# Two attention sub-blocks and a three-layer FFN on eight cores: four rotating banks for scores and transposes, a second buffer for weight sums, other first loads, and the last slice by row halves

**Trace summary.** The page is one execution under the profiler, slowest core; times in us unless marked ns, Lnnn a source line. Parts: engine busy times, 40 slices in busy tenths (PEclk is TensorE's granted clock), DMA queues, the critical chain, the costliest instruction groups (busy, mean ns, idle before and its releaser), DMA issues.

```text
span 4975.9 us, 101571 instructions; the slowest of 8 cores (4963.9 to 4975.9 us)
## 1 busy us (share of the span) xinstructions
PE 4786.8 (96%) x38018; PEld 3457.5 (69%) x38018; DVE 2246.6 (45%) x5099; ACT 1339.8 (27%) x3289; POOL 356.4 (7%) x643
## 2 busy tenths in 40 slices
PE   4999999999999999999999999999999999999997
PEld 3555558887455555688888874788647886488843
DVE  4244443333555444443334446654466545654434
ACT  2555541111788887711100001000010000100001
POOL 0011101111110000011100000000000000000000
PEclk8999999999999999999999999999999999999998
DMA  7465548787666434487755567675676657675564
GB/s 198 87 133 113 109 93 165 151 174 156 167 159 146 112 87 97 113 197 160 159 149 151 151 191 241 221 244 153 216 248 223 210 152 233 229 248 186 152 198 161
DMA packets 408831, 837.49 MB, mean 168 GB/s; under 512 B 36643, under 2 KB 130980, under 8 KB 387108
## 3 DMA queue, kind: packets, MB, share of 16 engines
q1 hardware_dynamic: 316340, 570.40, 37.5%
q0 software_dynamic: 92016, 260.61, 25.1%
HBM read 797.31 MB, written 171.97 MB: 195 GB/s over the span
## 4 chain that ended last, share of the span: by engine, by line
PE 89%; DVE 4%; DMA 4%; issue 1%; DVEq 1%; ACT 1%; another core or an unknown queue 0%; SPq 0%; ACTq 0%
PE pb L973 31%; PE pb L919 18%; PE pb L1010 15%; PE pb L875 15%; PE pb L794 5%; PE pb L833 4%; DMA w<-big 2%; DMA big<-x 1%; PE pb L847 1%; DVE tmp L1222 1%; PE pb L812 1%; ACT tmp L1503 0%; DMA ring<-w 0%; DVE bnx L1089 0%; DVEq L1221 0%
## 5 line engine op out<-in xcount | busy, mean ns | idle before, releaser
L973 PE MATMUL pb<-big,ring 128*128 128x256 bf16 x14336 | 1571.1, 273 | 12.8 <-DVE big L1128 6.0
L973 PEld LDWEIGHTS pb<-big,ring 128*128 128x128 fp8e4 x14336 | 1402.9, 98 | 181.6 <-issue 18.1
L1503 ACT ACTIVATE tmp<-pb,eb_sb 128x64 bf16<-128x64 f32 (+4 forms) x2720 | 994.0, 444 | 488.5 <-PE pb L833 242.3
L875 PE MATMUL pb<-big,ring 128*128 128x512 bf16 x3904 | 1015.7, 380 | 0.1
L919 PE MATMUL pb<-ring,big 128*128 128x256 bf16 x8192 | 909.4, 273 | 1.3 <-DVE big L1232 1.3
L919 PEld LDWEIGHTS pb<-ring,big 128*128 128x128 bf16 x8192 | 798.9, 98 | 95.5 <-issue 1.5
L1010 PE MATMUL pb<-ring,big 128*128 128x512 fp8e4 x3584 | 782.5, 379 | 4.7 <-DMA ring<-w 2.9
L1010 PEld LDWEIGHTS pb<-ring,big 128*128 128x128 bf16 x3584 | 348.3, 98 | 416.6 <-issue 6.8
L875 PEld LDWEIGHTS pb<-big,ring 128*128 128x128 bf16 x3904 | 377.4, 98 | 311.1 <-issue 3.4
L794 PEld LDWEIGHTS pb<-Vb,tmp 128*128 128x128 bf16 x4352 | 342.0, 98 | 325.6 <-issue 91.4
L794 PE MATMUL pb<-Vb,tmp 128*128 128x129 bf16 x4352 | 467.9, 220 | 50.9 <-DVE tmp L1222 35.4
(11 more groups left out here) (104 smaller groups left out, 2588.2 us busy)
## 6 DMA issues: line engine op xcount, KB each, us to landing
ring<-w SPq DMA_DIRECT2D x1344, 256.0 KB, 2.7
w<-big SPq DMA_DIRECT2D x96, 896.0 KB, 6.4
ring<-wo POOLq DMA_DIRECT2D x256, 256.0 KB, 5.8
ring<-wq POOLq DMA_DIRECT2D x248, 256.0 KB, 5.1
big<-k SPq DMA_DIRECT2D x96, 512.0 KB, 8.0
xf<-x SPq DMA_DIRECT2D x30, 1024.0 KB, 14.9
xf<-x1sp POOLq DMA_DIRECT2D x26, 1024.0 KB, 9.3
xf<-x POOLq DMA_DIRECT2D x24, 1024.0 KB, 8.7
```

The lines of the kernel that those rows point to most:

```text
L875: m = t.matmul(pb[b][:, :].rearrange("p (t n) -> p t n", t=4), w, xn_moving(i, c), start=(c == 0), stop=(c == 31))
L973: m = t.matmul(half2(bk), piece8(n)[:, c * 128:(c + 1) * 128], op_moving(src, SLOT_OF[k], c), start=(c == 0 and k in (0, 1, 2, 6)), stop=( ...
L1503: m = s.activation(PT[:, g % NPT, off:off + w], pb[SB[g % 3]][:, off:off + w], AF.Exp, bias=eb[:, col:col + 1], scale=SCALE)
```

**Timings so far.**

| what | value |
|---|---|
| time, median of 3 runs (lowest) | 4989.08 us (4986.36) |
| the profiled execution: its time, its span | 4977.56 us, 4975.9 us |
| spans of the eight cores | 4963.9 to 4975.9 us |
| PE busy | 4786.8 us (96%) |
| DVE busy | 2246.6 us (45%) |
| ACT busy | 1339.8 us (27%) |
| granted clock of PE, mean of each core | 0.990 to 0.992 |
| DMA | 837.49 MB, mean 168 GB/s |

**Reference program.**

```python
def _layernorm(x, axis=-1, eps=1e-5): ...   # mean 0, variance 1, no gain

def _L0_attn_ref(x, Wqkv, Wo):              # 32 query heads of 128, one K and one V head
    qkv = x @ Wqkv
    q, k, v = ...
    scores = einsum('bqhd,bkd->bhqk', q, k) * d ** -0.5 + alibi
    scores = where(causal, scores, -1e30)
    return (softmax(scores) @ v).reshape(B, S, H) @ Wo

def _L0_ffn_ref(x, k0, s0, k1, s1, k2, s2): # k0, k1, k2: boolean 4096 x 4096, used as +1 / -1
    h = relu(s0 * (x @ pm(k0))) * 2.0
    h = relu(s1 * (ei(h) @ pm(k1))) * 2.0   # ei: inputs from 3277 on times -4
    return s2 * (ei(h) @ pm(k2))

x = x + _layernorm(_L0_attn_ref(_layernorm(x), Wqkv, Wo))
x = x + _layernorm(_L0_ffn_ref(_layernorm(x), k0, s0, k1, s1, k2, s2))
```

**Change tried.** Seven things are changed:

- Scores and the transposes of a head's result take banks 2, 3, 6, 7 in one rotation (`SCORE_BANK`, `BACK_BANK`); the products with V keep banks 4 and 5.
- Units of weight sums made during the QKV stages go by turns into `made` and into the row buffer `xf` (`MADE_IN`); each has its own store semaphore. Idle steps after a unit go from 4 to 1 in the QKV stages.
- The loads of rows into `xf` that stood in the QKV stage, or ahead of the store of the last slice of Wo, come after the last store from `xf`.
- At the start SP loads row tiles 0 to 3 only; GpSimd loads tiles 4 to 7 between the six kept blocks, and the first kept block waits for the first half of tile 3. The second halves of tiles 0 to 2 are normalised by ScalarE.
- The transposes of the tiles of block 1 stand one or two units later (`T_UNIT`).
- The last slice of f3 of the last block computes row tiles 0 and 2 first (r = 0), then 1 and 3 (r = 1), so its weight pieces are loaded twice, those of k = 0 once and ahead of time. Mean, variance and output of the first two tiles are computed during the second half.
- The four stores of the end are split between the queues of SP and GpSimd.

```diff
-SB = (2, 3, 7)
+SB = (2, 3, 6, 7)
 PVB = (4, 5)
-AT0 = 6
 T0 = 6
+END_ORDER = (0, 2, 1, 3)
...
-REST = 4
+REST = {("qkv", 0): 1, ("wo", 0): 4, ("qkv", 1): 1, ("wo", 1): 4}
 UNITS_IN = {("qkv", 0): 22, ("wo", 0): 10, ("qkv", 1): 52, ("wo", 1): 12}
+MADE_IN = []
+for _st, _k in UNITS_IN.items():
+    for _ in range(_k):
+        MADE_IN.append(len(MADE_IN) % 2 if _st[0] == "qkv" else 0)
...
+SCORE_BANK, BACK_BANK = {}, {}
+_at = 0
+for _P in (0, 1):
+    _n = len(STEPS[_P])
+    for _j in range(_n + LAG + 3):
+        if _j >= LAG + 3:
+            _i, _h, _kt = STEPS[_P][_j - LAG - 3]
+            if _kt == 4 * _i + 3:
+                BACK_BANK[HEAD_AT[_i, _h]] = SB[_at % 4]
+                _at += 1
+        if _j < _n:
+            SCORE_BANK[STEP_BASE[_P] + _j] = SB[_at % 4]
+            _at += 1
...
-T_UNIT = (1, 2, 4, 5)
+T_UNIT = (2, 3, 4, 5)
...
-    def made():
+    def made(u):
+        if MADE_IN[u]:
+            return xf[:, 0:7 * 256].bitcast(U32)
         return big[:, MADE:MADE + 7 * KIB].bitcast(U32)
...
+    def made_stored(e, u, b):
+        if stores_before(u, b):
+            e.wait_ge(sMSt[b], 16 * stores_before(u, b))
...
+                gp.wait_ge(sRow3, 16)
                 for p in range(KEEP):
-                    if p < 3:
-                        gp.wait_ge(sRow[p + 1], 32)
+                    if p >= 2:
+                        if p in (2, 3):
+                            gp.wait_ge(sZA, p - 1)
+                        if p == 5:
+                            gp.wait_ge(sZN, 5)
+                        row_load(gp, p + 2)
                     gp.dma_start(out=kept(p), in_=wq_h[QKV_ORDER[p]]
                                  ).then_inc(sKept[p], 16)
...
-                for n in range(8):
-                    i, tl = n // 4, n % 4
-                    if n in (4, 5, 7):
-                        sy.wait_ge(sZN, {4: 1, 5: 2, 7: 5}[n])
...
+                for n in range(4):
+                    row_load(sy, n)
                 raw_load(sy, 0)
                 raw_load(sy, 1)
                 u = 0
                 for k in range(UNITS_IN["qkv", 0]):
                     making(u)
                     u += 1
-                    if k == 2:
-                        x_load(sy, XUSE[0])
+                made_stored(sy, u, 1)
+                x_load(sy, XUSE[0])
                 for s in range(16):
...
-                    if s % 2:
+                    if s % 2 and s < 15:
                         x_load(sy, XUSE[s // 2 + 1])
                     y_store(sy, s)
                 for k in range(UNITS_IN["qkv", 1]):
                     making(u)
                     u += 1
+                made_stored(sy, u, 1)
+                x_load(sy, XUSE[8])
...
                 def back(i, h):
                     hh = HEAD_AT[i, h]
                     tw.wait_ge(sATe, 2 * hh + 2)
-                    bank(AT0)
+                    b = BACK_BANK[hh]
+                    bank(b)
...
+                def end_slice(src):
+                    n0 = BASE["f3", 3] + 84
+                    jj = JB["f3", 3] + 3
+                    tw.wait_ge(sLastK, 16)
+                    for r in range(2):
+                        for k in range(7):
+                            bk = G3[(jj + k % 3) % 3][r]
+                            if k < 3:
+                                bank(bk)
+                            if k == 3:
+                                tw.wait_ge(sM23, 2 * jj + r + 1)
+                            if k > 3:
+                                tw.wait_ge(sV3, 12 * jj + 6 * r + k - 3)
+                            for q4 in range(4):
+                                n = n0 + 24 * r + 4 * (k - 1) + q4
+                                if k:
+                                    landed(n)
+                                w = piece8(n) if k else last_kept(q4)
+                                for ii in range(4):
+                                    c = 4 * q4 + ii
+                                    m = t.matmul(pb[bk][:, :],
+                                                 op_tile(src, SLOT_OF[k], r, c),
+                                                 w[:, ii * 512:(ii + 1) * 512],
+                                                 start=(c == 0 and k in (0, 1, 2, 6)),
+                                                 stop=(c == 15),
+                                                 skip_group_check=True)
+                                if k:
+                                    m.then_inc(sPc, 1)
+                            if not k:
+                                m.then_inc(sFirst, 1)
...
-                    if u:
-                        vw.wait_ge(sMSt, 16 * u)
+                    made_stored(vw, u, MADE_IN[u])
...
-                        for _ in range(REST):
+                        for _ in range(rest_of(u)):
                             yield
...
+                def end_rows(r):
+                    vw.wait_ge(sRs, RQ["f", 3, r] + 1)
...
+                    for tl in (r, r + 2):
+                        vw.wait_ge(sEnd[tl], 32)
+                        for hf in range(2):
+                            lo, hi = hf * 2048, (hf + 1) * 2048
+                            part = row((2, 3, tl))[:, lo:hi]
+                            v.scalar_tensor_tensor(
+                                part, y3tm(tl, lo, hi), rss[:, tl:tl + 1], part,
+                                ALU.mult, ALU.add).then_inc(sTail, 1)
+                            yield
...
+                def upper_half(n):
+                    sw.wait_ge(sNm, n + 1)
+                    s.drain()
+                    s.activation(nbx[:, n % 2:n % 2 + 1], nmx[:, n % 2:n % 2 + 1],
+                                 AF.Identity, scale=rsx[:, n % 2:n % 2 + 1])
+                    s.drain()
+                    s.activation(zn_half(0, 0, n, 1), row((0, 0, n))[:, 2048:4096],
+                                 AF.Identity, bias=nbx[:, n % 2:n % 2 + 1],
+                                 scale=rsx[:, n % 2:n % 2 + 1]).then_inc(sZA, 1)
```

More of the change, by code:

```diff
@@ L146 @@
         XUSE += [(1, _i + 1, _tl) for _tl in LN_ORDER[1]]
-XUSE += [(2, 3, _tl) for _tl in range(4)]
+XUSE += [(2, 3, _tl) for _tl in END_ORDER]
 XI = {use: n for n, use in enumerate(XUSE)}
@@ L178 @@
             RQ["x", 1, _i + 1, _tl] = len(RQ)
-    RQ["f", _i] = len(RQ)
+    if _i < 3:
+        RQ["f", _i] = len(RQ)
+for _r in range(2):
+    RQ["f", 3, _r] = len(RQ)
 def h_base(i):
@@ L367, in build_program @@
     pt = {n: pb[n].ap().bitcast(BF16).rearrange("p (c n) -> p c n", n=128)
-          for n in (T0, T0 + 1)}
+          for n in (2, 3, T0, T0 + 1)}
     def sem(name):
@@ L573, in y_load, with row_load @@
                 ).then_inc(sYR[1 if i else 0][tl], 16)
+    def row_load(e, n):
+        if n in (4, 5):
+            e.wait_ge(sZN, n - 3)
+        for hf in range(2):
+            e.dma_start(out=row((0, n // 4, n % 4))[:, hf * 2048:(hf + 1) * 2048],
+                        in_=x_h[n * 128:n * 128 + 128, hf * 2048:(hf + 1) * 2048]
+                        ).then_inc(sRow3 if (n, hf) == (3, 0) else sRow[n], 16)
     def x_load(e, use):
@@ L689, in _ @@
                 gp.wait_ge(sPc, BASE["f3", 3])
-                for tl in range(1, 4):
+                for tl in (2, 1, 3):
                     x_load(gp, (2, 3, tl))
+                for tl in (0, 2):
+                    x_store(gp, (2, 3, tl))
             @blk.sync
@@ L699, in ring_load @@
                     layer = FFN.index(kind)
-                    sw.wait_ge(sMSt, 16 * 32 * (layer + 1))
+                    for b in range(2):
+                        sw.wait_ge(sMSt[b], 16 * stores_before(32 * (layer + 1), b))
                     for m in range(lo, hi):
@@ L705, in ring_load @@
                             at = 7 * (m // 7) + STORED_AT[m % 7]
-                        else:
-                            at = 28 * (m // 28) + 4 * STORED_AT[m % 28 // 4] + m % 4
+                        elif m < 84 or i < 3:
+                            at = 28 * (m // 28) + 4 * STORED_AT[m % 28 // 4] + m % 4
+                        else:
+                            at = (84 + 4 * STORED_AT[1 + (m - 84) % 24 // 4] + m % 4)
+                        if stage == ("f3", 3) and m == 40:
+                            first = 84 + 4 * STORED_AT[0]
+                            sy.dma_start(
+                                out=big[:, GA + 48 * KIB:GA + 56 * KIB].bitcast(
+                                    U8).rearrange("p (k f) -> p k f", k=4),
+                                in_=w8_h[2][first:first + 4].rearrange(
+                                    "k p f -> p k f")).then_inc(sLastK, 16)
                         sy.dma_start(out=pieceu(n), in_=w8_h[layer][at]
@@ L761, in _ @@
                 for stage in ORDER[4:]:
-                    ring_load(stage, 0, 112)
-                for tl in range(4):
+                    ring_load(stage, 0, npieces(stage))
+                for tl in (1, 3):
                     x_store(sy, (2, 3, tl))
                 for hf in range(2):
```

(104 more changed lines are left out.)

89 lines of the change are left out of this document (54 added, 35 removed).

**Predicted.** PE was taken to bound the kernel, with no matmul going away, so gains come from its idle time: 16 + 6 + 18 + 10 + 7 = 57 us; a little kept back, 4989 - 54 = 4935 us, range 4908 to 4966.

**Effect.** Change in run time: -1.3%.

| | median | lowest |
|---|---|---|
| before (4 runs beside the changed kernel) | 5338.72 us | 4986.36 us |
| changed (4 runs) | 5198.99 us | 4920.3 us |
| ratio changed to before | 0.9868 (95% interval 0.984 to 0.9897) | |

The ratio applied to the 4989.08 us of before gives 4923 us, a gain of 66 us, 1.3%.

What follows compares the result with a forecast made beforehand.

Steps and rivals of the forecast that it cites:

- Start of the second pass: Second pass's start: two buffers and no row load before the slice's store remove nearly all of PE's 16 us wait.
- the lowered clock: Behind the gap at the second pass's start: an estimated 6 us of lowered clock should go too.
- a row load ahead of the store: Second pass's start: having no row load ahead of the slice's store was to help two buffers remove the 16 us.
- Waits for the divisions: Attention: PE waits 35.4 us in 71 small pieces because VectorE reaches divisions late; some 18 us come back.
- half of the total was lateness: Attention: some 18 of 35.4 us of division waits come back; the rest is latency of the steps themselves.
- First loads: Kernel start: rows before weights start dense work some 12 us sooner; 10 us taken as gain.
- the bytes are the same: First loads: bytes stay equal and PE then waits for kept blocks, so 10 us is taken, not 12.
- The end: After PE's last matmul: four of eight output passes move into the last slice's second half; 9 us less 2, so 7.
- contention: Last slice's second half: pieces wanted twice as fast while output is stored; 2 us taken off.
- The banks: Attention: the four-bank rotation by itself gives nothing, since a score's bank was already free in time.

**Why the prediction's sum came near while two of its terms were wrong.**

**The main cause.** The kernel gained 66 us by the ratio of 0.9868 (0.984 to 0.9897), nearly all of it idle time of PE: 189.1 us without work became 131.1 us, and PE's busy time fell by 6.6 us through the clock. Three parts brought it, each measured by putting it back alone: the second buffer for weight sums with its shorter pauses 31 us (4945.92 against 4914.54 us; 27 us of them without the moved row loads), the first loads 24 us (4938.27 us, one time), the last slice by row halves 12.5 us (4927.1 us). Together they are 68 of the 75 us by which the changed kernel was faster beside these runs; the other 7 are not assigned, and the times scatter by as much. The rotation of four banks brought nothing (4916.2 us with the old banks, on a chip where before was 5 us slower).

**The predicted time.** 4935 us with 4908 to 4966 was forecast. The median of the four runs as they came, 5198.99 us, is outside it, as that of before beside them, 5338.72 us, is beyond its first median of 4989.08. The step that failed there is a tacit one: the forecast started from 4989 us, a time at a granted clock of 0.99, and priced no run at a lower clock, while the cores of two of the four runs had means of 0.875 to 0.926. By the ratio the time is 4923 us, 12 us under the forecast and inside the range.

**Start of the second pass: the wait right, the clock too large.** The prediction had PE wait 6.8 and 9.5 us there because VectorE waits for stores out of one buffer, and took 16 us for it and 6 for the lowered clock. From 1140 to 1300 us PE was without work for 18.0 us before and for 1.7 us after. VectorE's waits for stores of sums in this stretch went from 40.9 us to none. With the single buffer and its longer pauses put back alone, PE's two waits were 9.5 and 3.5 us again; buffer and pauses were not parted. The clock was worth 3 us: behind the gap of 6.81 us 128 matmuls took 8.64 us, before it 7.31 us, and behind that of 9.51 us six took 2.77 against 1.46 us. So the 22 us were about 19. That a row load ahead of the store shared the blame was not borne out: without it, but with one buffer, the waits stayed. The Trainium skill, Trainium Kernel Development and Optimization, section Best Practices, says to double-buffer so that transfers overlap compute; this trace agrees, with VectorE's wait for the stores of sums over the whole span at 225.8 us with one buffer and 123.5 us with two.

**Waits for the divisions: right kind, too large.** The prediction gave back 18 of 35.4 us. They fell to 29.7 us, by 5.7 us. The waits one by one tell why: both kernels have 68 waits of at most 1.3 us, which add up to 29.2 us before and 29.7 us after. The kernel before had three more, of 1.73, 2.11 and 2.27 us, and these went with the second buffer; with one buffer and the old row loads put back the longest was 2.2 us again. On the other cores it is the same: 31.0 to 39.0 us before, 29.7 or 29.8 us on each of the eight after. The step that failed is the guess that half of the total was lateness; the count of 71 with a longest of 2.3 us already told that most of the waits were short. Part of the shortfall came back where nothing was forecast. PE waited 13.9 us for ScalarE's exponentials before, 8.5 after, and 16.7 with one buffer and the old row loads put back (9.4 to 14.5, 6.8 to 9.8 and 9.4 to 16.7 us over the eight cores). The likely reason is that late masks had held them up: ScalarE's longest wait for a mask was 3.9, 2.8 and 5.7 us in these three traces. This was not tested by itself.

**First loads: too small by more than half.** The prediction had the dense work start 12 us sooner and then took 2 us off, since the bytes are the same and PE would wait for kept blocks, the first column blocks of Wqkv. The start came 13.3 us sooner (69.49 to 56.22 us), and then 10.8 us more were gained where 2 were to be lost. The kernel before had two gaps of 7.15 and 6.62 us in that stretch, behind VectorE's waits of 10.80 and 10.57 us for row tiles; row tiles and weight blocks by turns left five short ones of 6.0 us in all, and PE waited 2.7 us for weight blocks. Nor did the matmuls behind the gaps run at half speed any longer, though the first product itself took 8.49 us instead of 7.07; over the first 140 us the mean granted clock rose from 0.84 to 0.99. The step that failed is "the bytes are the same": the tiles that PE needed next stood behind weight blocks, and both gaps could be read in the timeline before. ScalarE's share in the normalising and the later transposes were put back in the same run, so what they gave beside the order of the loads stays open.

**The end: right, somewhat larger.** Nine us of passes less and 2 us of contention were forecast, 7 in sum. The tail behind the last matmul went from 33.6 to 22.3 us, 11.3 us less, and putting the slice back cost 12.5 us. The passes gave the 9 us. The contention did not come: PE was busy 26.96 of 27 us in the second half, at 279 GB/s. The other 2 us lie behind the last pass: from its end to the end of the kernel it took 9.6 us before and 7.6 us after, with half of the output already gone and the final stores on two queues. Which of the two gave them was not measured.

**The banks: right.** The reason given was that three banks are free in time already, since the product three steps earlier has waited for the same exponentials. With the old banks the waits for the divisions are the same 68 of 29.7 us, and no score product waits for a bank.

So the four terms of 22, 18, 10 and 7 us measured about 19, 6 (11 with the exponentials), 24 and 11 to 12.5 us. The divisions were too large by 12 us, the first loads too small by 14, and it was luck that the two misses nearly cancelled each other.

**What to carry to other kernels.**

An engine that works off side jobs in a fixed order hands each of its waits on to the critical work behind it: look not at its busy share (45% here) but at the waits ahead of something that the matmul engine needs. List the waits of a group one by one before pricing it: here 68 short ones, 29 us together, were there before and after, and the three long ones went. When bytes are loaded by several engines at the start, order them as they are used: here the gaps between the first products counted almost as much (10.8 us) as the moment of the first (13.3 us).

**What the runs showed of the hardware.**

A gap of 6.62 us was paid twice. The eight matmuls of 512 columns a little behind it took 3.62 us against 1.89 us for the same eight at the next turn, 1.2 against 2.4 GHz of granted clock. Behind the changed kernel's gap of 1.78 us the eight took 1.89 us. Behind a gap of 4.02 us in another of its executions, at a granted clock of 1.00 up to the gap and of 0.50 behind it, they took 3.57 us:

```profile
106.80 3.57 PE L943 MATMUL pb<-big 128*128 128x512 bf16 x8 [4.02 <-DMA big<-wq]
```

The Trainium skill, TensorE: Matmul & The Clock Gate, section HAM oscillation, describes just this: a wait for a transfer between groups of matmuls brings the clock down, and the next group starts at half rate. This row agrees.

A store of 896 KB out of the buffer of sums had a median of 6.4 us from issue to landing in the kernel before, yet where the second pass began the chain of waits held 11.19 and 10.72 us for two of them, and VectorE's longest wait there was 10.8 us. The median of a transfer did not tell here what the wait behind it would be.
